# Idle TensorE products in the waits of two norms, and FFN activations split from PSUM by two engines

**Profile.** One profiled execution on the slowest core, in us unless ns is written; L12 is line 12 of the kernel. 1 busy time (PEld: TensorE's weight loads), 2 busy tenths in 40 slices (PEclk: granted clock), 3 DMA queues, 4 the chain that ended last, 5 costly groups with the idle time before them and its releaser, 6 DMA issues.

```text
span 554.7 us, 6874 instructions
## 1 busy us (share of the span) xinstructions
PE 511.4 (92%) x2488; PEld 324.4 (58%) x2488; DVE 342.3 (62%) x511; ACT 289.4 (52%) x496; POOL 326.3 (59%) x217
## 2 busy tenths in 40 slices
PE   4999999999999999999999999999777976799996
PEld 3777775454454454454554545565265543589996
DVE  3388884666756677755777733432526985607885
ACT  2768735344277554277664454454448873224552
POOL 2432627877768998768998787765968000302441
PEclk9999999999999999999999999999967587689999
DMA  5222003000000000000000370000580000000000
GB/s 208 77 76 77 1 1 92 1 1 1 0 0 1 2 0 1 1 0 1 1 2 13 139 302 1 0 1 1 180 276 0 0 2 1 1 0 1 2 2 20
DMA packets 11642, 20.59 MB, mean 37 GB/s; under 512 B 1110, under 2 KB 7896, under 8 KB 11224
## 3 DMA queue, kind: packets, MB, share of 16 engines
q1 hardware_dynamic: 11608, 20.15, 10.7%
HBM read 19.88 MB, written 0.26 MB: 36 GB/s over the span
## 4 chain that ended last, share of the span: by engine, by line
PE 82%; DVE 10%; ACT 5%; issue 1%; DMA 1%; POOL 0%; SPq 0%; ACTq 0%; DVEq 0%
PE ACC L1112 19%; PE S L1101 11%; PE S L1102 10%; PE S L1283 6%; PE MX L1005 5%; PE ACC L1325 5%; PE MX L1020 4%; PE S L1043 4%; DVE mpart L756 3%; PE S L1055 3%; PE S L974 2%; PE MX L1240 2%; ACT ex L646 2%; PE S L1189 2%; DMA wq_sb<-wq_dram 1%
## 5 line engine op out<-in xcount | busy, mean ns | idle before, releaser
L417 POOL TENSOR_TENSOR sum_p<-sum_p,probs 128x512 f32<-128x512 f32 (+1 forms) x124 | 220.2, 1776 | 55.5 <-ACT probs L570 40.0
L570 ACT ACTIVATE probs<-S 128x1024 f32<-128x1024 f32 x128 | 126.2, 1025 | 130.9 <-PE S L1102 130.1
L756 DVE TENSOR_REDUCE mpart<-MX 128x2 f32<-128x1024 f32 x112 | 137.0, 1223 | 74.6 <-PE MX L1005 45.1
L1112 PE MATMUL ACC<-probs,V 128*64 128x512 f32 x512 | 123.5, 604 | 0.0
L1101 PE MATMUL S<-Q,K 128*128 128x512 f32 x256 | 103.9, 406 | 3.0 <-ACT Q L479 2.5
L1102 PE MATMUL S<-Q,K 65*128 65x512 f32 x256 | 101.3, 396 | 0.0
L801 DVE TENSOR_TENSOR ACC<-ACC,probs 128x512 f32<-128x512 f32 x65 | 45.2, 696 | 37.1 <-ACT probs L570 37.0
L1101 PEld LDWEIGHTS S<-Q,K 128*128 128x128 f32 x256 | 48.4, 189 | 27.1 <-issue 5.7
L1112 PEld LDWEIGHTS ACC<-probs,V 128*64 128x64 f32 x512 | 31.2, 136 | 54.0 <-issue 42.9
L1102 PEld LDWEIGHTS S<-Q,K 65*128 65x128 f32 x256 | 48.6, 190 | 9.0
L473 POOL TENSOR_TENSOR w2hl<-w_sb,w2hl 128x256 fp32r<-128x256 f32 x32 | 23.4, 738 | 44.4 <-ACT w2hl L479 44.4
(11 more groups left out here) (212 smaller groups left out, 885.4 us busy)
## 6 DMA issues: line engine op xcount, KB each, us to landing
w_sb<-w_dram SPq DMA_DIRECT2D x2, 4096.0 KB, 13.2
raw<-ctxT_dram SPq DMA_DIRECT2D x8, 512.0 KB, 3.7
sw_sb<-sw_dram SPq DMA_DIRECT2D x2, 1024.0 KB, 13.4
wq_sb<-wq_dram SPq DMA_DIRECT2D x1, 1024.0 KB, 6.9
wo_sb<-wo_dram SPq DMA_DIRECT2D x1, 1024.0 KB, 5.1
awk_sb<-awk_dram SPq DMA_DIRECT2D x2, 512.0 KB, 5.4
awq_sb<-awq_dram SPq DMA_DIRECT2D x1, 512.0 KB, 4.0
xs<-x_dram SPq DMA_DIRECT2D x1, 256.0 KB, 2.8
```

The costliest lines, as they stand in the source:

```text
L417: nc.gpsimd.tensor_tensor(total[:, cols], total[:, cols], probs[:, T % RING, cols], op=ALU.add).then_inc(psum_added, 1)
L570: nc.scalar.activation(probs[:, T % RING], S[T % 2].rearrange("p u q -> p (u q)"), ACT.Exp, scale=XSCALE).then_inc(probs_ready, 1)
L756: nc.vector.tensor_reduce(mpart[:, c, 2 * u:2 * u + 2], src[:], AX.X, ALU.max).then_inc(mx_reduced, 1)
L1112: last = mm(ACC[HD * b:HD * b + HD, 0, :], V[:, t, g * HD:g * HD + HD], probs[:, T % RING, b * 512:b * 512 + 512], start=(t == 0), stop=(t ...
```

**Timings so far.**

| what | value |
|---|---|
| median of three runs | 556.88 us (555.5 to 557.07) |
| the profiled execution's own time | 556.54 us |
| its span in the trace | 554.7 us |
| mean granted TensorE clock over the span | 0.95 |
| PE busy | 511.4 us, 92% |
| DVE, ACT, POOL busy | 342.3, 289.4, 326.3 us |
| share of PE in the chain that ended last | 82% |
| granted clock, 394 to 398 us | 1.00 |
| granted clock, 398 to 401.6 us | 0.84 |
| granted clock, 401.6 to 409 us (in three stretches) | 0.50 |
| granted clock, 412 to 420 us | 1.00 |
| granted clock, 466 to 472.8 us | 1.00 |
| granted clock, 472.8 to 476.2 us | 0.91 |
| granted clock, 476.2 to 488 us (in six stretches) | 0.50 |
| last output projection of cross-attention (L1128 x4, at 400.0) | 1.66 us |
| transposes of the second and third norm (L962 x4, at 405.23 and 476.27) | 1.10 and 1.13 us |
| transposes ahead of the attention's output (L962 x4, at 468.81) | 0.60 us |
| router (L1266, L1267, 12 instructions, 477.91 to 481.30) | 3.39 us |
| third hidden unit (L1283 x6, at 486.16) and first shared product (L1325 x4, at 487.74) | 1.58 and 1.66 us |
| the same pair from 490 us on | 0.71 and 0.86 us |
| one bf16 mask product of 256 columns (L1216, at 456.06) | 0.12 us |
| split of xnT on DVE (L732, L733, at 477.89) | 0.76 and 1.40 us |
| wait of PE for onT (at 469.4) | 1.4 us |

**Reference program.**

```python
x = x + xattn(layernorm(x), ctx)   # 16 query heads, 4 KV heads of 64, softmax, Wo
x = x + attn(layernorm(x))         # 16 heads of 16, causal,
                                   # softmax(q k1) - sigmoid(lam) * softmax(q k2),
                                   # divided by the row sum of |.|, times v, Wo
x = x + ffn(layernorm(x))

def ffn(xf):
    probs = softmax(xf @ router_w + router_b)      # 64 experts
    tw, ti = top_k(probs, 8); tw = tw / sum(tw)
    routed = sum over experts e of cw[:, e] * (silu(xf @ W1[e] + B1[e]) @ W2[e] + B2[e])
    shared = sum over 2 of silu(xf @ SW1 + SB1) @ SW2 + SB2
    return routed + shared
```

**Patch.** Products of a bf16 identity with a bf16 mask, 256 columns each, are issued on TensorE into banks that nobody reads: 16 and 7 ahead of the waits for the last two output projections, 30 ahead of the second norm's transposes and 4 behind them, 9 ahead of the wait for the attention's scaled output, 29 ahead of the third norm's transposes and 4 behind them. In the third norm the high part `xh` of the transposed activations is written straight from PSUM, one half by VectorE and one by ScalarE, instead of by VectorE from `xnT`; VectorE then subtracts as before. GpSimd's copies to `sel` start after `x_split` instead of `xn_ready`. The router's logits go to `ACC` instead of `S[1]`; the third hidden unit no longer waits for the exponentials, and the two products of the shared bias `sb2`, which open the sums in `ACC`, do so instead and stand after that unit.

```diff
--- before.py
+++ after.py
@@ -308,7 +308,7 @@
         as_shared = sem("as_shared")
         rden_ready, rdenT_psum, onT_ready = sem("rden_ready"), sem("rdenT_psum"), sem("onT_ready")
 
-        w1_hi, w1_split, x_split, r_psum, rmax_ready, rexp_ready, cw_ready, cw_split, cwT_psum, cwT_ready = (sem(n) for n in ("w1_hi", "w1_split", "x_split", "r_psum", "rmax_ready", "rexp_ready", "cw_ready", "cw_split", "cwT_psum", "cwT_ready"))
+        w1_hi, w1_split, x_high, x_split, r_psum, rmax_ready, rexp_ready, cw_ready, cw_split, cwT_psum, cwT_ready = (sem(n) for n in ("w1_hi", "w1_split", "x_high", "x_split", "r_psum", "rmax_ready", "rexp_ready", "cw_ready", "cw_split", "cwT_psum", "cwT_ready"))
         w2_hi, w2_split, hid_hi = sem("w2_hi"), sem("w2_split"), sem("hid_hi")
         sel_ready, vs_zero, rdenT_ready = sem("sel_ready"), sem("vs_zero"), sem("rdenT_ready")
         h_psum, h_act, cw_psum, h_scaled, ffn_out, f_psum, res_ready = (sem(n) for n in ("h_psum", "h_act", "cw_psum", "h_scaled", "ffn_out", "f_psum", "res_ready"))
@@ -465,7 +465,7 @@
                 if p == WR:
                     inverse_deviation(2)
                     pool.wait_ge(as_psum, 3 * AH // 2)
-                    pool.wait_ge(xn_ready, 3 * TT)
+                    pool.wait_ge(x_split, 1)
                     for k in range(4):
                         e = slice(k * E // 4, (k + 1) * E // 4)
                         nc.gpsimd.tensor_copy(sel[:, e, :], sel1[:, e].unsqueeze(2).to_broadcast([P, E // 4, EH])).then_inc(sel_ready, 1)
@@ -675,9 +675,10 @@
 
 
             norm_copy(2)
+            copy(xh[:, 1, :], MX[:, 1, 0:TOK]).then_inc(x_high, 1)
             for t in range(TT):
                 act.wait_ge(rmax_ready, t + 1)
-                nc.scalar.activation(pexp[:, t, :], S[1][:, t, 0:E], ACT.Exp, bias=rmax[:, t:t + 1], accum_out=psum_e[:, t:t + 1]).then_inc(rexp_ready, 1)
+                nc.scalar.activation(pexp[:, t, :], ACC[:, t, 0:E], ACT.Exp, bias=rmax[:, t:t + 1], accum_out=psum_e[:, t:t + 1]).then_inc(rexp_ready, 1)
             for u in range(UNITS):
                 act.wait_ge(h_psum, u + 1)
                 if u >= FR:
@@ -725,8 +726,10 @@
                 dve.wait_ge(xnT_psum, n + 1)
                 nc.vector.tensor_copy(xnT[:, 0, :], MX[:, 0, 0:TOK]).then_inc(xnT_ready, 1)
                 if n == 2:
+                    step(nc.vector.tensor_copy(xh[:, 0, :], MX[:, 0, 0:TOK]))
                     dve.wait_ge(xnT_ready, CT * (n + 1))
-                    split(xh, xl, xnT).then_inc(x_split, 1)
+                    dve.wait_ge(x_high, 1)
+                    nc.vector.tensor_tensor(xl[:], xnT[:], xh[:].bitcast(F32), op=ALU.subtract).then_inc(x_split, 1)
 
             def split(hi, lo, src):
                 step(nc.vector.tensor_copy(hi[:], src[:]))
@@ -918,7 +921,7 @@
 
             for t in range(TT):
                 dve.wait_ge(r_psum, t + 1)
-                nc.vector.tensor_reduce(rmax[:, t:t + 1], S[1][:, t, 0:E], AX.X, ALU.max, negate=True).then_inc(rmax_ready, 1)
+                nc.vector.tensor_reduce(rmax[:, t:t + 1], ACC[:, t, 0:E], AX.X, ALU.max, negate=True).then_inc(rmax_ready, 1)
             for t in range(TT):
                 dve.wait_ge(rexp_ready, t + 1)
                 step(nc.vector.reciprocal(prec[:, t:t + 1], psum_e[:, t:t + 1]))
@@ -953,6 +956,12 @@
         @block.tensor
         def _(pe):
             mm = nc.tensor.matmul
+            def idle(dst, n):
+                for _ in range(n):
+                    mm(dst[:, 0:TOK], identb[:], maskb.rearrange("p m k -> p (m k)"), start=True, stop=True)
 
             def transposed(src, dst, ready, count, done):
 
@@ -1173,6 +1182,7 @@
                         sums(g - 1)
             sums(KV - 1)
             for n in range(2 * KV - 2, 2 * KV):
+                idle(S[1][:, 0], (16, 7)[n - 2 * KV + 2])
                 pe.wait_ge(o_last, n - 2 * KV + 3)
                 for t in range(TT):
                     last = project(n, t)
@@ -1180,7 +1190,9 @@
 
 
             pe.wait_ge(small_in, 16 * SMALL)
+            idle(S[1][:, 0], 30)
             transposed(xn, xnT_banks, xn_ready, 2 * TT, xnT_psum)
+            idle(S[1][:, 0], 4)
             pe.wait_ge(xnT_ready, CT * 2)
             pe.wait_ge(aw_in, 16 * 5)
             for dst, w in ((S[0], awq_sb), (S[1], awk1_sb), (ACC, awk2_sb)):
@@ -1252,6 +1264,7 @@
                 if k >= 4 and k % 2 == 0:
                     a_outputs(k // 2 - 2)
             transposed(rden_d, [MX[:, 0, c * TOK:c * TOK + TOK] for c in range(CT)], rden_ready, 1, rdenT_psum)
+            idle(ACC[:, 1], 9)
             pe.wait_ge(onT_ready, 1)
             for t in range(TT):
                 for c in range(CT):
@@ -1259,18 +1272,18 @@
             last.then_inc(y_psum, 1)
 
 
+            idle(ACC[:, 1], 29)
             transposed(xn, xnT_banks, xn_ready, 3 * TT, xnT_psum)
+            idle(ACC[:, 1], 4)
             pe.wait_ge(xnT_ready, CT * 3)
             for t in range(TT):
                 for c in range(CT):
-                    mm(S[1][:, t, 0:E], xnT[:, c, t * P:t * P + P], rw_sb[:, c, :], start=(c == 0), stop=False)
-                mm(S[1][:, t, 0:E], ones[0:1, :], rb_sb[0:1, :], start=False, stop=True).then_inc(r_psum, 1)
+                    mm(ACC[:, t, 0:E], xnT[:, c, t * P:t * P + P], rw_sb[:, c, :], start=(c == 0), stop=False)
+                mm(ACC[:, t, 0:E], ones[0:1, :], rb_sb[0:1, :], start=False, stop=True).then_inc(r_psum, 1)
 
             def hidden(u):
                 if u >= FR:
                     pe.wait_ge(h_act, u - FR + 1)
-                if u == 2:
-                    pe.wait_ge(rexp_ready, TT)
                 dst = (S[0][:, 0, 0:TOK], S[0][:, 1, 0:TOK], S[1][:, 0, 0:TOK])[u % FR]
                 if u == 0:
                     pe.wait_ge(w1_split, W1_CHUNKS + SW1_CHUNKS)
@@ -1296,8 +1309,6 @@
 
             hidden(0)
             hidden(1)
-            for t in range(TT):
-                mm(ACC[:, t, 0:D], ones[0:2, :], sb2_sb[:], start=True, stop=False)
             for u in range(UNITS):
                 if u == SHT - 4:
                     pe.wait_ge(cw_split, 1)
@@ -1306,6 +1317,10 @@
                     last.then_inc(cwT_psum, 1)
                 if u + 2 < UNITS:
                     hidden(u + 2)
+                if u == 0:
+                    pe.wait_ge(rexp_ready, TT)
+                    for t in range(TT):
+                        mm(ACC[:, t, 0:D], ones[0:2, :], sb2_sb[:], start=True, stop=False)
                 if u == SHT - 1:
                     pe.wait_ge(cwT_ready, 1)
                     for t in range(TT):
```

**Outcome.** Run time went down by 1.5%.

The changed kernel takes 548.12 us as the median of four runs (547.5 to 548.93), against 556.19 us before: a ratio of 0.9847, with a 95% interval from 0.9818 to 0.9876. The profiled execution took 548.93 us and its span is 547.1 us.

The account below looks back on a forecast made before the run. Around both norms one serial chain, VectorE's statistics then TensorE's products at half clock, was taken to set the end. Removing 3.4 and 6.3 us of excess, 9.7 in all, less 0.3 for edges, gave 547.5 us, range 545.5 to 551.5.

Parts of the forecast that it names:

- The excess is the same products at half clock, priced by the same instructions later in the kernel: Behind both norms' waits, products at clock 0.50 take longer than elsewhere: 3.4 us second norm, 6.3 us third, removable.
- The idle products fit into their waits: Last reciprocals and both norms: at 0.12 us each they fit at full clock, about 0.1 us lost in each norm.
- The second norm's gain arrives at the end: Second norm: its 3.4 us counts in full in the 9.7 us sum, with no loss in the attention behind it.
- The new split costs nothing: Third norm: the split is ready near 478.6 us, the router ends near 479.0 us, so it costs nothing.
- The moves of the router and the bias products give nothing of their own: Third norm and first hidden units: the sum has no separate term for these moves.
- The strongest way to a slower kernel: the clock falls all the same: Both norms: idle products take 0.24 us each, long runs overshoot by some 3.5 us; about 566 us; slower 0.03.
- 0.3 had been allowed for: Whole sum: 0.3 us taken off the 9.7 us for edges.

**Why the prediction was right.**

The forecast was 547.5 us, 9.4 below the 556.88 of the kernel before; 548.12 came, 8.1 below a median of 556.19.

**Main cause.** TensorE's granted clock was 0.50 of full speed, 1.2 GHz, behind the holes in its work where it waited for the last reciprocals and for the two norms; idle products in those holes kept it at 1.00. The kernel before with nothing added but the idle products took 548.90 us, against 556.27 us before and 548.12 us with the whole change (before: 556.19): 7.4 of 8.1 us. The Trainium skill, in the page "TensorE: Matmul & The Clock Gate", Part 1, describes a gate that sets the array's clock by how busy it has lately been, with two levels, 1.2 and 2.4 GHz; these traces agree, with 0.50 behind the holes and 1.00 where they are filled.

Point by point:

- *The excess is the same products at half clock, priced by the same instructions later in the kernel.* Right in kind, too high in size. Forecast 3.4 us for the last projections and the second norm; 2.88 came: 0.5 from the last output projection (0.8 forecast), 0.4 from transposes and copies (0.5), 1.9 from the attention's projections (2.1). Forecast 6.3 us for the third; 5.49 came. In the third norm the transposes and copies gave 0.46 us (0.5 forecast) and the router 1.42 us (1.6 forecast). The first three hidden units, the bias products and the first shared product went from 8.10 to 4.46 us, 3.64 where 4.2 was forecast: at full clock they took 2.34, 1.06 and 1.06 us, not the 2.13, 0.87 and 0.86 that steady rows give.
- *The idle products fit into their waits.* Right. 30 took 3.44 us and 29 took 3.33 us, and TensorE still waited 0.2 and 0.3 us for the two norms; the residual sum to the transposes took 3.46 us where it had taken 3.54, and 3.43 where it had taken 3.42. The short runs fitted too: of 3.3 us of waiting for the last reciprocals 0.7 were left, although the second of these two waits had been 1.0 us and not the 1.7 that the forecast gave it.
- *The second norm's gain arrives at the end.* This step failed: the sum put nothing at what the stage behind would lose. The attention behind it grew from 49.64 to 51.31 us, so 1.67 of the 2.88 us were given back. It starts 3 us earlier, but GpSimd's splits of the FFN's weights before it start only 1.1 us earlier, so they now lie over VectorE's first differences, which took 3.86 us from the reciprocal on instead of 2.59: 1.27 of the 1.67 us. The other 0.4 us go with the granted clock of the attention, on average 0.67 over that stage where it had been 0.69; over all eight traces the rest of the stage is by and large longer the lower its clock, but no run tests that alone, and why it was lower is open. With those splits held back until the differences were done, the same instructions took 2.02 us, the attention 49.00 us, and the kernel 545.22 us. With no idle products in the second norm, and so the later start, the attention took 49.36 us, and the kernel 550.08 us. The Trainium skill, in the page "SBUF — State Buffer", section "SBUF: two separate sides", says that a VectorE instruction with two inputs in SBUF and a GpSimd instruction that reads SBUF take turns on one pair of ports, the loser blocked for a whole instruction. The trace agrees: two instructions on two elements in each partition took 1.31 us beside GpSimd and 0.35 us without it.
- *The new split costs nothing.* Right, and it is worth 0.8 us once the clock is up: without it and the later copies on GpSimd the first hidden product started 0.77 us late, just behind the end of the split. The forecast put no gain on it. The same subtraction of 128x512 took 1.40 us beside GpSimd's copies and 0.69 us ahead of them, so the later copies have a share in this; which of the two moves would have been enough alone was not run.
- *The moves of the router and the bias products give nothing of their own.* The forecast had no term for them, and with the idle products in place they show none beyond the 0.8 us of the point above. Without idle products the moves took the kernel to 553.75 us, 2.5 below before; the late place of the two bias products alone gave 553.82 us, 2.8 below its 556.63. In the kernel before, these products, on 2 of 128 rows, ran for 2.0 us between the second and third hidden unit, and the clock came back 11.3 us after the router began; with them behind the third unit it came back after 8.0 us. That their place does it is shown; that the few rows do it is only argued. The gains do not add, 7.4 and 2.5 us alone and 8.1 together, since the idle products remove the low stretch that the late place shortens.
- *The strongest way to a slower kernel: the clock falls all the same.* It did not, in either norm.

The sum was forecast at 9.4 us, and 8.1 came by the medians and 7.6 by the two traces. In the traces the terms were 1.3 us too high, of which 0.3 had been allowed for, the attention took back 1.7 us that was not in the sum, and 0.8 us at the very end came unforecast: from the last vector sum to the end the kernel took 2.6 us instead of 3.4, in the wait for the output's store. The three traces without idle products in the third norm show a wait of 2.6 to 2.8 us there, the five with them 1.8 us. Why is open. That the forecast came within 0.6 us of the time is in part luck: the unforecast 0.8 us hid half of what the attention took back, and the kernel before, 556.88 us as the median of three runs, came out 0.7 us lower with a fourth.

**What to carry to other kernels.**

Read the granted clock behind every wait of a TensorE-bound stage, and price the products that follow by the same instructions at the other level; products that nobody reads, cut to fit just inside the wait, cost no time and give that excess back, but they must fill it: half a filling kept the clock in one norm and lost it in the other. Then look at what the earlier start now lies on: here GpSimd's background work had to move as well, and moving it gave another 2.9 us by the medians, 2.3 of them in the attention. And where the clock cannot be kept, try the order of what stands between the hole and its return: here two products on 2 rows, put behind six more on 128 rows, brought it back 3.3 us sooner, counted from the router's start.

**What the runs showed of the hardware.**

- A low stretch behind a hole was not of one length: read from windows of 1 us, the clock stayed at 0.50 for 10.2 us behind the last reciprocals and 13.7 us behind the third norm in the kernel before, and for 13.6 and 10.2 us with the moves alone.
- The clock did not wait for the longest hole. In the kernel before it fell at 400.5 us, behind waits of 2.3 and 1.0 us and ahead of the second norm's 3.6 us; with half fillings it fell at 406.7 us, behind one of 1.9 us.
- Two float32 products on 2 rows, of 256 columns, took 2.0 us at half clock and 1.06 us at full clock; two on 128 rows took 1.66 us at half clock, and at full clock 1.06 us directly behind the former and 0.87 us later on. Here the products on few rows were not cheaper.
- A VectorE cast of 128x512 took 0.76 us and 1.22 us in two traces beside the same GpSimd copies, so the price of that overlap isn't fixed.
